# A 5x5 depthwise convolution on patches of 8x16 pixels, by two float32 contractions per channel

### What does this kernel compute?

```python
qkv = jnp.einsum('oc,bchw->bohw', w_qkv, x)            # 384 channels
dw = jax.lax.conv_general_dilated(qkv, w_dw, window_strides=(1, 1), padding=[(2, 2), (2, 2)],
        dimension_numbers=('NCHW', 'OIHW', 'NCHW'), feature_group_count=384)   # 5x5, each channel alone
agg = jnp.einsum('goi,bgihw->bgohw', w_pw, dw.reshape(B, G, I, H, W))          # 48 groups of 8 channels
ms = jnp.concatenate([qkv, agg.reshape(B, 384, H, W)], axis=1)
att = _relu_linear_att(ms, H, W)                       # q, k, v of 8 channels per head
p = jnp.einsum('oc,bchw->bohw', w_proj, att)           # then scale, bias and + x
```

### What does the change do?

A tile becomes a patch of 8 rows by 16 columns; stage one orders its pixels so while it makes the halves of x1. For each group, eight transfers gather the rim of two pixels around every patch onto the 128 partitions of a new tensor halo (the corners with the sides), and GpSimd clears the columns where a side lies outside the image. A channel is then two float32 contractions: own block and rim, each with a 128x128 matrix that the host has filled. ScalarE and VectorE copy own block and rim into contiguous columns; nothing is split. The results go out in the order channel, tile. The aggregated q goes to DRAM with one transfer per head, and stage three reads it in longer rows and puts the pixels back in order where it multiplies. Renamed and reordered views of the 1x1 mix and of the k times v sums are left out of the diff.

```diff
 def load_taps(sp, args, keep, h, s):
 
-
-    for first in range(0, P, QUADRANT):
-        left, right = max(0, TAPS_FIRST - (first + QUADRANT - 1)), min(3 * P, TAPS_END - first)
-        sp.dma_start(keep["hankel"][s][first:first + QUADRANT, :, left:right],
-                     bass.AP(args["taps"].tensor, (s * HEADS + h) * D * TAPS_ROW + first + left,
-                             [[1, QUADRANT], [TAPS_ROW, D], [1, right - left]])).then_inc(keep["taps_loaded"][s], 16)
+    sp.dma_start(keep["taps"][s][:].rearrange("p a d m -> p (a d m)"),
+                 args["taps"][bass.ds(s * HEADS + h, 1), :, :].rearrange("g p e -> (g p) e")).then_inc(keep["taps_loaded"][s], 16)
+
+
+def tiled(x):
+
+    return x.rearrange("p (t r c) -> p t r c", t=STEP_TILES, c=PATCH_COLS)
+
+
+def by_patch(x):
+
+    return x.rearrange("p (r t c) -> p t r c", t=STEP_TILES, c=PATCH_COLS)
...
-                    act.copy(x1_hi[:, jb % 2, :], x1[:, jb, :]).then_inc(x1_hi_done, 1)
+                    act.copy(tiled(x1_hi[:, jb % 2, :]), by_patch(x1[:, jb, :])).then_inc(x1_hi_done, 1)
...
+            def load_halo(h, s):
+
+                group = raw_dram[bass.ds(s * HEADS + h, 1), :, :].rearrange("g (r c) e -> (g r) c e", c=PATCH_COLS)
+                flat = halo[s][:].rearrange("p t d -> p (t d)")
+                DOWN, ROW = STEP_TILES * D, BATCH_TILES * D
+
+                def side(first, rows, cols, shift):
+                    n = (rows.stop - rows.start) * (cols.stop - cols.start)
+                    to, end = max(0, -shift * D), TILES * D + min(0, -shift * D)
+                    sp.dma_start(flat[first:first + n, to:end], group[rows, cols, to + shift * D:end + shift * D]).then_inc(halo_loaded[s], 16)
+
+                def batches(first, rows, cols, shift):
+                    n = (rows.stop - rows.start) * (cols.stop - cols.start)
+                    to, end = max(0, -shift * D), ROW + min(0, -shift * D)
+                    sp.dma_start(flat[first:first + n, :].rearrange("p (b e) -> p b e", e=ROW)[:, :, to:end],
+                                 group[rows, cols, :].rearrange("r c (b e) -> r (c b) e", e=ROW)[:, :, to + shift * D:end + shift * D]
+                                 ).then_inc(halo_loaded[s], 16)
+
+                above, below, left, right = slice(PATCH_ROWS - 2, PATCH_ROWS), slice(0, 2), slice(PATCH_COLS - 2, PATCH_COLS), slice(0, 2)
+                batches(0, above, slice(0, PATCH_COLS), -STEP_TILES)
+                batches(QUADRANT, below, slice(0, PATCH_COLS), STEP_TILES)
+                for first, cols, shift in ((2 * QUADRANT, left, -1), (3 * QUADRANT, right, 1)):
+                    side(first, slice(0, PATCH_ROWS), cols, shift)
+                    batches(first + 2 * PATCH_ROWS, above, cols, shift - STEP_TILES)
+                    batches(first + 2 * PATCH_ROWS + 4, below, cols, shift + STEP_TILES)
+
             def slot(h, s):
                 n = KINDS * h + s
                 hl, sl = back(h, s, -2, KINDS)
                 if within(hl, HEADS):
 
                     if past(n, 1):
-                        sp.wait_ge(taps_lo_done, PAIRS * n)
-                    load_taps(sp, args, keep, hl, sl)
-                    if past(n, 1):
-                        sp.wait_ge(raw_lo_done, PAIRS * n)
+                        sp.wait_ge(own_done, PAIRS * n)
                     else:
                         sp.wait_ge(keep["head_stored"][sl], 16)
                     if not past(h, 1) and s == 1:
                         sp.wait_ge(raw_stored, ALL_STORED)
                     load_raw(hl, sl)
+                    if past(n, 1):
+                        sp.wait_ge(rim_done, PAIRS * n)
+                    load_halo(hl, sl)
+                    if past(n, 1):
+                        sp.wait_ge(dw_mm, PAIRS * n)
+                    load_taps(sp, args, keep, hl, sl)
...
-                    for i in range(SETS):
-                        sp.dma_start(qa_dram[i * SET_TILES:(i + 1) * SET_TILES, bass.ds(h * D, D), :], q_agg[:, i, :]).then_inc(q_stored, 16)
+                    sp.dma_start(qa_dram[:, bass.ds(h * D, D), :].rearrange("i d (t x) -> (d t) i x", x=P), q_agg).then_inc(q_stored, 16)
...
-                corners = bass.AP(hankel[s], 0, [list(hankel[s][:].ap[0]), [W, D * BLOCKS], [W - 2, 2], [1, 2]])
-                mask = spread(keep["consts"][:, CORNER:CORNER + 4].rearrange("p (a b) -> p a b", b=2), 1, D * BLOCKS)
-                pool.tensor_tensor(corners, corners, mask, ALU.mult).then_inc(corners_done, 1)
+                pool.wait_ge(halo_loaded[s], 16 * HALO_PARTS * (h + 1))
+                columns = halo[s][:].rearrange("p (r t) d -> p r t d", t=STEP_TILES)
+                n = KINDS * h + s
+                if past(n, 1):
+                    pool.wait_ge(pw_ready, 2 * h + s)
+                for i, (first, t, done) in enumerate(((2 * QUADRANT, 0, left_clean), (3 * QUADRANT, STEP_TILES - 1, halo_clean))):
+                    part = slice(first, first + QUADRANT)
+                    zeros = spread(spread(zero[part, 0], 1, TILES // STEP_TILES), 2, D)
+                    pool.tensor_tensor(columns[part, :, t, :], zeros, zeros, ALU.add).then_inc(done, 1)
+                    pool.wait_ge(done, n + 1)
...
             def convolve(h, s, k):
                 pair = HEAD_PAIRS * h + PAIRS * s + k
-                pe.wait_ge(taps_lo_done, pair + 1)
-                pe.wait_ge(raw_lo_done, pair + 1)
+                if k == 0:
+                    pe.wait_ge(taps_loaded[s], 16 * (h + 1))
+                pe.wait_ge(own_done, pair + 1)
+                pe.wait_ge(rim_done, pair + 1)
                 if past(pair, 2):
                     pe.wait_ge(dw_out, pair - 1)
                 for c in range(2):
-                    out = ps_dw[k % 2][:, c, :].rearrange("p (b t) -> p b t", b=B)
-
-                    for m in range(3):
-                        at = slice(m * P, (m + 1) * P)
-                        tiles = slice(m, m + BATCH_TILES)
-                        pe.matmul(out, hankel_hi[k][:, c, at], raw_hi[k][:, c, :, tiles], start=m == 0, stop=False)
-                        pe.matmul(out, hankel_hi[k][:, c, at], raw_lo[k][:, c, :, tiles], start=False, stop=False)
-                        mm = pe.matmul(out, hankel_lo[k][:, c, at], raw_hi[k][:, c, :, tiles], start=False, stop=m == 2)
+                    pe.matmul(ps_dw[k % 2][:, c, :], taps[s][:, 0, 2 * k + c, :], own[k][:, c, :], start=True, stop=False)
+                    mm = pe.matmul(ps_dw[k % 2][:, c, :], taps[s][:, 1, 2 * k + c, :], rim[k][:, c, :], start=False, stop=True)
                 mm.then_inc(dw_mm, 1)
...
-            def taps_upper(h, s, k):
+            def take_own(h, s, k):
                 pair = HEAD_PAIRS * h + PAIRS * s + k
                 if k == 0:
-                    act.wait_ge(corners_done, KINDS * h + s + 1)
+                    act.wait_ge(raw_loaded[s], 16 * (h + 1))
                 if past(pair, PAIRS):
                     act.wait_ge(dw_mm, pair - PAIRS + 1)
-                act.copy(hankel_hi[k][:], hankel[s][:, 2 * k:2 * k + 2, :]).then_inc(taps_hi_done, 1)
-
-            def raw_upper(h, s, k):
-                if k == 0:
-                    act.wait_ge(raw_loaded[s], 16 * (h + 1))
-                act.copy(raw_hi[k][:, :, :, 1:1 + BATCH_TILES],
-                         raw[s][:, :, 2 * k:2 * k + 2].rearrange("p (b t) c -> p c b t", b=B)).then_inc(raw_hi_done, 1)
+                act.copy(own[k][:], raw[s][:, :, 2 * k:2 * k + 2].rearrange("p t c -> p c t")).then_inc(own_done, 1)
...
-            def split_lo(h, s, k):
+            def take_rim(h, s, k):
 
                 pair = HEAD_PAIRS * h + PAIRS * s + k
-                dve.wait_ge(taps_hi_done, pair + 1)
-                dve.tensor_tensor(hankel_lo[k][:], hankel[s][:, 2 * k:2 * k + 2, :], hankel_hi[k][:].bitcast(F32),
-                                  ALU.subtract).then_inc(taps_lo_done, 1)
-                dve.wait_ge(raw_hi_done, pair + 1)
-                for c in range(2):
-                    sub = dve.tensor_tensor(raw_lo[k][:, c, :, 1:1 + BATCH_TILES],
-                                            raw[s][:, :, 2 * k + c].rearrange("p (b t) -> p b t", b=B),
-                                            raw_hi[k][:, c, :, 1:1 + BATCH_TILES].bitcast(F32), ALU.subtract)
-                sub.then_inc(raw_lo_done, 1)
+                if k == 0:
+                    dve.wait_ge(halo_clean, KINDS * h + s + 1)
+                if past(pair, PAIRS):
+                    dve.wait_ge(dw_mm, pair - PAIRS + 1)
+                dve.tensor_copy(rim[k][:], halo[s][:, :, 2 * k:2 * k + 2].rearrange("p t c -> p c t")).then_inc(rim_done, 1)
...
-                pair_of = slice(2 * k, 2 * k + 2)
                 if s == 1 and k == 0 and not past(h, 1):
 
                     dve.wait_ge(raw_stored, ALL_STORED)
-                if s < 2:
-                    dst = dw[s][:, :, pair_of].rearrange("p t c -> p c t")
```

(128 more changed lines are left out.)

6 lines of the change are left out of this document (2 added, 4 removed).

### What does the profiler show before the change?

How to read it: one execution, slowest core, us unless ns; L and a number is a source line. 1 busy time by engine, 2 the same in 40 slices (tenths; PEclk the granted TensorE clock), 3 DMA queues, 4 the chain that set the end, 5 groups by cost and what they waited for, 6 DMA issues and landing times. The chain is left out here.

```text
span 1459.0 us, 34708 instructions
## 1 busy us (share of the span) xinstructions
PE 1378.8 (95%) x11553; PEld 1194.4 (82%) x11553; DVE 1292.3 (89%) x2285; ACT 868.9 (60%) x1547; POOL 345.7 (24%) x319
## 2 busy tenths in 40 slices
PE   5999999999998699999999999999999989999999
PEld 4888898898887699888999888999888975555554
DVE  5999999999997799999999999999999956777777
ACT  3665666666655577666667666667666734333332
POOL 3333343434332111110111110111110103333331
PEclk9999999999999799999999999999999989999999
DMA  5555665665664985678766678766678344666663
GB/s 137 152 178 168 213 192 160 208 194 168 196 210 133 266 187 150 180 195 204 172 160 160 174 196 203 172 160 159 175 197 202 90 130 134 206 205 207 205 205 123
DMA packets 265765, 260.00 MB, mean 178 GB/s; under 512 B 13440, under 2 KB 226688, under 8 KB 259584
## 3 DMA queue, kind: packets, MB, share of 16 engines
q1 hardware_dynamic: 265728, 259.53, 64.9%
HBM read 158.82 MB, written 100.66 MB: 178 GB/s over the span
## 5 line engine op out<-in xcount | busy, mean ns | idle before, releaser
L716 PE MATMUL ps_dw<-raw_hi,hankel_hi 128*128 128x256 f32 x1152 | 348.2, 302 | 22.7 <-DVE raw_lo L881 9.4
L718 PE MATMUL ps_dw<-raw_hi,hankel_lo 128*128 128x256 f32 x1152 | 332.3, 288 | 0.0
L717 PE MATMUL ps_dw<-raw_lo,hankel_hi 128*128 128x256 f32 x1152 | 331.8, 288 | 0.0
L716 PEld LDWEIGHTS ps_dw<-raw_hi,hankel_hi 128*128 128x128 f32 x1152 | 220.9, 192 | 32.3 <-issue 32.3
L881 DVE TENSOR_TENSOR raw_lo<-raw_stage,raw_hi 128x256 fp32r<-128x256 f32 x384 | 234.2, 655 | 12.8 <-ACT raw_hi L819 8.0
L819 ACT CAST raw_hi<-raw_stage 128x512 fp32r<-128x512 f32 x192 | 228.3, 1189 | 10.3 <-DMA raw_stage<-raw_qkv 10.3
L717 PEld LDWEIGHTS ps_dw<-raw_lo,hankel_hi 128*128 128x128 f32 x1152 | 221.0, 192 | 0.0
L718 PEld LDWEIGHTS ps_dw<-raw_hi,hankel_lo 128*128 128x128 f32 x1152 | 220.5, 191 | 0.0
L877 DVE TENSOR_TENSOR hankel_lo<-hankel,hankel_hi 128x768 fp32r<-128x768 f32 x192 | 186.0, 969 | 8.2 <-ACT hankel_hi L814 8.0
L814 ACT CAST hankel_hi<-hankel 128x768 fp32r<-128x768 f32 x192 | 161.2, 840 | 4.6 <-DVE dw_v L951 3.6
L1103 PE MATMUL ps_p<-q_over_den,fold 128*128 128x512 f32 x256 | 126.7, 618 | 0.0
(11 more groups left out here) (152 smaller groups left out, 3105.1 us busy)
## 6 DMA issues: line engine op xcount, KB each, us to landing
raw_stage<-raw_qkv SPq DMA_DIRECT2D x48, 1024.0 KB, 8.7
raw_qkv<-raw_stage SPq DMA_DIRECT2D x15, 3072.0 KB, 12.4
hankel<-in_taps SPq DMA_DIRECT2D x96, 292.0 KB, 5.8
hankel<-in_taps SPq DMA_DIRECT2D x96, 290.0 KB, 6.5
x_in<-in_x SPq DMA_DIRECT2D x64, 256.0 KB, 3.5
x_steps<-x SPq DMA_DIRECT2D x64, 256.0 KB, 2.2
q_aggregated<-raw_stage SPq DMA_DIRECT2D x256, 64.0 KB, 2.0
raw_stage<-q_aggregated SPq DMA_DIRECT2D x64, 256.0 KB, 3.5
```

Source lines behind the costliest of these rows:

```text
L716: pe.matmul(out, hankel_hi[k][:, c, at], raw_hi[k][:, c, :, tiles], start=m == 0, stop=False)
L717: pe.matmul(out, hankel_hi[k][:, c, at], raw_lo[k][:, c, :, tiles], start=False, stop=False)
L718: mm = pe.matmul(out, hankel_lo[k][:, c, at], raw_hi[k][:, c, :, tiles], start=False, stop=m == 2)
```

### How fast was the old version?

| what | value |
|---|---|
| median of three runs | 1460.9 us (1460.76 to 1461.49) |
| the profiled execution, its time | 1460.85 us |
| its span in the profile | 1459.0 us |
| granted TensorE clock, mean | 0.988 |
| TensorE, VectorE, ScalarE, GpSimd busy | 95%, 89%, 60%, 24% |
| stage two, about | 500 to 1200 us |
| the DMA queue | 259.53 MB in 265728 packets, 64.9% of the 16 engines' span |

### What was predicted before the run?

Transfers (about 36 us per head) level with TensorE (about 35.5) were to bound the middle stage: 37 us per head, 6.6 us less, 106 us over 16 heads, giving 1358 us, range 1320 to 1405 us.

### What happened to the run time?

Slower: a run takes 3.8% more time than it did.

The kernel became slower: 1516.74 us, the median of four runs (1514.88 to 1518.58), against 1461.2 us (1460.76 to 1463.20). The ratio is 1.0377 with a 95% interval of 1.0357 to 1.0397.

A forecast was written before the change was run, and what follows sets the result against it.

The forecast's parts named there:

- VectorE stops setting the pace: Middle stage: VectorE loses two splits per pair, gains one 1.13 us strided copy, falls from 42.7 to about 29 us per head.
- TensorE's price: Middle stage: a float32 matmul of 256 columns costs 0.43 us, 1.7 us for four; TensorE needs about 35.5 us per head.
- The transfers, 36 to 40 us per head: Middle stage's queue: rim adds about 2.5 MB per head; 40 us at 251 GB/s, estimated 36 with 8 KB tap rows.
- The strongest way to a slower kernel: Middle stage: gathers, some over four partitions, run slow; 220 GB/s gives 44.5 us per head, near 1480 us; slower: chance 0.05.
- A start-up loss of a few us: Start of middle stage: first rim is gathered only after raw rows are stored and cleaned on GpSimd; a few us lost.
- Stages one and three unchanged: The stages before and after the middle stage keep their work.

The follow-up runs named there:

- even corners: Against the changed kernel, all four corner transfers read 16 neighbouring pixels and fill 16 partitions instead of 4, so they go to 16 engines; 1450.27 us.

### Why was the prediction wrong?

The forecast was 1358 us, 7% faster; the kernel took 1516.74 us, 3.8% more than before.

The main cause: the six transfers per group that gather the sides and the corners of the rim have 8 and 2 as the outermost count of their source, so that each uses only 8 or 2 of the 16 DMA engines (a rim's eight transfers made 62 semaphore increments, not 128). The queue then waits for a few engines: for 27.5% of the time between 600 and 1000 us at most eight packets were in flight. SyncE is held up in its issues, which stood for 351 of those 400 us, and raw channels, rim and taps of the next groups come late: a block of raw channels landed 16.2 us after its issue instead of 8.7. With the same bytes, the same piece sizes and the same order, but those six transfers on all 16 engines, the kernel took 1315.44 us, 201 us less. That holds with reads near together (1315.44) and far apart (1314.93), and with only the two side transfers back on 8 engines it took 1448.59 us though they read near together. With all of them on 16 engines SyncE's issues stood for 194 of 400 us, and at most eight packets were in flight for less than 1% of the time. What stays open is how the loss divides between full engines and the longer issues of such transfers (a median of 0.64 us instead of 0.38 for a corner).

Point by point:

- **VectorE stops setting the pace: right.** Its two splits per pair of channels (lower halves of taps and of pixels) went; the stage has it 43% busy instead of 98%. The rim copy took 0.624 us, not the 1.13 us that was taken from the old output copy. That copy wrote at a stride of 32 bytes, this one reads at it. The new output copy writes runs of 64 bytes and took 0.69 us. Both errors lie on the safe side and off the path.
- **TensorE's price, 0.43 us for a float32 matmul of 256 columns, and 35.5 us per head: right, shown by experiment.** With the rim spread evenly over all engines the starts are 0.43 us apart. With the rim cut to 8 KB TensorE was full and a head (three groups of eight channels) took 34.3 us; the kernel took 1306.25 us.
- **The transfers, 36 to 40 us per head: this step failed.** The prediction divided the new bytes by the rate of the 16 engines together in the kernel before (251 GB/s) and said that transfers "come level with TensorE". The bytes were right: 9.9 MB per head. The rate is not a property of the queue: spread over all engines the same bytes moved at 290 GB/s, as the rim is really gathered at 208 GB/s, 47.5 us per head. Nor would the forecast have been met otherwise: with the rim spread evenly a head took 34.7 us and not the 37 that were expected, and the kernel's 1315.44 us lie below the forecast range. The two access patterns in the diff showed it: `group[rows, cols, ...]` begins with 2 or 8 pixel rows. By the rule of the Trainium skill ("DMA: Bandwidth & Descriptors", section "Why a DMA increments its semaphore by 16 and not by 1") that means 2 or 8 engines; the 62 increments per group agree.
- **The strongest way to a slower kernel** was named as gathers that run far below the present rate, with 1480 us, at a chance of 0.05 for slower. The direction is what happened, the size was short: 220 GB/s were reckoned with, 208 measured. The reason given, few partitions on the receiving side, was only half of it: a side fills 16 partitions and still gets 8 engines, because its source begins with 8. The chance was far too small for a change that puts six transfers of a new shape into the only queue.
- **A start-up loss of a few us, because the first rim comes late: smaller.** The first convolution matmul starts at 484.6 us instead of 483.4.
- **Stages one and three unchanged: right.** 27 us between the stages and 239.5 us of denominators in both.

There is a second cost inside the first. TensorE's waits pull its granted clock down, to 0.89 on average between 800 and 1160 us; right behind a wait of 9 us it was at 0.50, that is at 1.2 GHz. With the rim spread evenly it was 1.00. What the lower clock adds by itself wasn't measured.

### What carries over to other kernels?

Before costing a new transfer, write down the outermost count of its source and its destination as they stand once neighbouring dimensions are merged, and ask how many engines it gets; here bytes over the mean rate was no guide for transfers with 2 and 8. It is worth asking whether a gather that takes a few rows of a block can be ordered so that its outermost count is 16 or more; that wasn't tried here with the right pixels. In the profile, look at three things together: how long issues stand on the queue, the DMA share meanwhile, and the number of packets in flight. Here the issues stood for 351 of 400 us at a mean share of 80%, with stretches of two or eight packets. Long issues alone are no sign: with the evenly spread rim six of them stood for more than 3 us in 400 us, on a full queue, and TensorE was busy throughout.

### What did the runs show of the hardware that was not expected?

- **The DMA share is no measure of what is left.** With even corners but sides on 8 engines the queue showed 97% at 222 GB/s; with the sides even too it showed 105% at 290 GB/s. A packet's recorded time isn't fixed: packets of 8192 bytes took 494 ns on average in the first and 382 ns in the second.
- **3.5% of the bytes can be 13% of a stage.** The corners made twice, four more transfers and 112 KB more per group, cost 102 us in the kernel.
- **The same bytes can take longer to issue.** Corner transfers of the same bytes and pieces took SyncE a median of 0.64 us each with 8 pieces on each of 4 partitions, and 0.38 us with 2 on each of 16.
- **The stride cost more on the writing side.** VectorE copied 512 elements per partition in 0.62 us where it read at a stride of 32 bytes in SBUF, and in 1.13 us where, in the kernel before, it read PSUM and wrote at that stride. Reading PSUM and writing runs of 64 bytes took 0.69 us, so it isn't PSUM. ScalarE took 1.14 us for the same reading copy that VectorE did in 0.62.
